# GpSimd's long adds behind the selections, and a reordered head, in a one-block vision tower

**Profile.** The page is one execution under the profiler, slowest core; times in us unless marked ns, Lnnn a source line. Parts: engine busy times, 40 slices in busy tenths (PEclk is TensorE's granted clock), DMA queues, the critical chain, the costliest instruction groups (busy, mean ns, idle before and its releaser), DMA issues.

```text
span 4906.6 us, 100851 instructions
## 1 busy us (share of the span) xinstructions
PE 4421.7 (90%) x27908; PEld 3580.4 (73%) x27908; DVE 4728.4 (96%) x23859; ACT 3142.3 (64%) x9261; POOL 2888.7 (59%) x5052
## 2 busy tenths in 40 slices
PE   5899999999999999999999999999999999999986
PEld 4777777777777777777777777777777777777764
DVE  2899999999999999999999999999999999999996
ACT  2666666666666666666666666666666666666653
POOL 3656656656556656556556566556566566566553
PEclk8899999999999999999999999999999999999996
DMA  4110111111101111111111101111101111111100
GB/s 96 20 23 12 23 16 19 23 22 13 23 14 22 23 18 18 23 13 22 23 14 22 23 12 23 23 12 23 23 12 23 23 12 23 21 14 23 14 3 4
DMA packets 164399, 99.43 MB, mean 20 GB/s; under 512 B 62642, under 2 KB 163356, under 8 KB 163612
## 3 DMA queue, kind: packets, MB, share of 16 engines
q1 hardware_dynamic: 163836, 92.98, 14.7%
HBM read 82.51 MB, written 9.63 MB: 19 GB/s over the span
## 4 chain that ended last, share of the span: by engine, by line
DVE 62%; PE 29%; issue 5%; ACT 3%; POOL 1%; SPq 1%; DMA 0%; POOLq 0%; DVEq 0%; ACTq 0%
DVE sc L1520 30%; DVE m L1516 26%; PE TOKB L365 8%; DVE z L1531 4%; PE PROJ L403 4%; PE AVB L526 3%; PE PROJ L413 2%; PE PTB L509 2%; PE MISC L537 2%; ACT x_side L793 1%; PE PROJ L497 1%; PE PROJ L437 1%; PE PROJ L440 1%; DVE mn L1531 1%; ACT x_side L802 1%
## 5 line engine op out<-in xcount | busy, mean ns | idle before, releaser
L1520 DVE MATCH_REPLACE8 sc<-m,sc 128x196 f32<-128x196 f32 x7104 | 2378.6, 338 | 0.0
L1516 DVE MAX8 m<-sc 128x8 f32<-128x196 f32 x7104 | 2162.3, 343 | 86.1 <-ACT xs L882 61.3
L1273 POOL TENSOR_TENSOR rv<-rs,mone 128x2 f32<-128x2 f32 (+1 forms) x608 | 422.1, 694 | 983.4 <-ACT z L890 983.4
L890 ACT ACTIVATE z<-z,mn 128x196 f32<-128x196 f32 x1184 | 533.7, 453 | 393.0 <-DVE mn L1531 390.6
L1265 POOL TENSOR_TENSOR xs<-xs,se 128x392 f32<-128x392 f32 x576 | 595.0, 1033 | 291.7 <-ACT xs L882 287.6
L365 PE MATMUL TOKB<-w_tok,xw 128*98 128x193 f32 x3072 | 656.5, 362 | 103.5 <-ACT ys L827 89.8
L365 PE MATMUL TOKB<-w_tok,x_side 128*98 128x193 f32 x3072 | 718.4, 377 | 0.0
L365 PEld LDWEIGHTS TOKB<-w_tok,x_side 128*98 128x98 f32 x3072 | 667.7, 305 | 49.7 <-issue 47.1
L365 PEld LDWEIGHTS TOKB<-w_tok,xw 128*98 128x98 f32 x3072 | 577.3, 256 | 165.2 <-issue 155.1
L403 PE MATMUL PROJ<-xnT,w_qkv 96*128 96x196 f32 x3072 | 582.3, 333 | 0.6 <-ACT xnT L844 0.6
L1276 POOL TENSOR_SCALAR z<-z,rv 128x196 f32<-128x196 f32 x1184 | 500.5, 435 | 60.6
(11 more groups left out here) (183 smaller groups left out, 7323.3 us busy)
## 6 DMA issues: line engine op xcount, KB each, us to landing
xw<-in_x SPq DMA_DIRECT2D x384, 182.0 KB
out_tokens<-o SPq DMA_DIRECT2D x64, 147.0 KB
xw<-in_x SPq DMA_DIRECT2D x384, 7.0 KB
w_tok<-in_wcorner SPq DMA_DIRECT2D x1, 2304.0 KB
ql<-qT SPq DMA_DIRECT2D x128, 6.0 KB, 1.9
w_qkv<-in_wqkv SPq DMA_DIRECT2D x1, 1728.0 KB
xw<-in_wcenter SPq DMA_DIRECT2D x1, 1152.0 KB
qT<-in_wqt SPq DMA_DIRECT2D x1, 576.0 KB
```

The lines of the kernel that those rows point to most:

```text
L890: last = A(z[i][:, j, :], z[i][:, j, :], ACT.Exp, bias=mn[i][:, j:j + 1], scale=-1.0, accum_out=rs[i][:, j:j + 1])
L1273: step(P.tensor_tensor(rv[i][:, 0:cols], rs[i][:, 0:cols], mone[:, 0:cols], ALU.pow), 1)
L1516: V.max(top[:, t, :], sc[i][:, j, :]).then_inc(steps, 1)
L1520: V.match_replace(out=sc[i][:, j, :], in_to_replace=top[:, t, :], in_values=sc[i][:, j, :], imm_value=-BIG).then_inc(steps, 1)
```

**Old kernel.**

- time, median of 3 runs: 4909.05 us (4908.81 to 4910.57)
- time of the profiled execution: 4908.37 us, span 4906.6 us
- busy in the span: VectorE 4728.4 us (96%), TensorE 4421.7 us (90%), ScalarE 3142.3 us (64%), GpSimd 2888.7 us (59%)
- VectorE's share of the chain that ended last: 62%
- VectorE busy in 0 to 200 us: 87.4 us
- VectorE busy in 200 to 4800 us: 4580.1 us of 4600
- VectorE busy in 4800 to 4907 us: 61.0 us

**Computes.**

```python
parts = [x] + [_shift2d(x, HALF * s[2], HALF * s[0]) for s in shifts]
patches = ...                                   # 196 tokens of 3840 values
h = ((patches - mu) * rsqrt(var + eps) * gamma + beta) @ W.T + b
# attention: 12 heads of 64, 196 tokens
dots = einsum('bhid,bhjd->bhij', q, k) * scale[None, :, None, None]
se = dots.mean(axis=1, keepdims=True)           # mean over the heads
dots = where(diag, -inf, dots)
_, idx = top_k(dots, int(n * 0.75))             # 147 of 196 are kept
dots = where(keep, dots, -inf) + se
attn = softmax(dots, axis=-1)
h = h + (attn @ v) @ w_out + b_out
# soft mixture of 8 experts with 4 slots each
logits = einsum('bmd,dnp->bmnp', l2norm(layernorm(h)), l2norm(slot_params) * scale)
D, C = softmax over tokens, softmax over slots
h = h + combine(C, gelu(D-mixed tokens @ W_down + b_down) @ W_up + b_up)
```

**Modification.** On GpSimd, `after_select(b, g)` waits until VectorE has finished the selection of group g of image b; calls of it now stand ahead of most of the long adds, and the order of the steps is another. The add of the attention's output bias leaves `norm1` and becomes a step of its own with its own semaphore. The lists of TensorE and ScalarE for a pair are reordered, with `up` and `combine` of an image one pair step earlier. In the head the small tables come first, the corner weights come in four pieces, the token product waits for the centring step by step, ScalarE scales wq in GpSimd's place, the product for the mean over the heads stands behind the first image's tokens, and the first scores stand behind two of the six q and k products.

```diff
             def after_select(b, g):
+                pool.wait_ge(selected, copied(b, g))
...
             # norm1
-                P.tensor_tensor(hb[n % 3][:], h[:], b_o[:], ALU.add).then_inc(xn_ready, 1)
+                last.then_inc(xn_ready, 1)
             # add_out_bias
+                P.tensor_tensor(hb[n % 3][:], h[:], b_o[:], ALU.add).then_inc(hb_ready, 1)
...
             # GpSimd, pair(b), a stretch of it
+                after_select(b, 2)
+                add_mean(b, 5)
+                normalise(b, 2)
+                norm1(b + 1)
                 mean2(b - 1)
+                add_out_bias(b + 1)
+                after_select(b, 3)
+                add_mean(b, 6)
+                normalise(b, 3)
                 norm2(b - 1)
+                after_select(b, 4)
+                add_mean(b, 7)
+                normalise(b, 4)
+                add_mean(b, 8)
                 sums4(b + 3, 0, 0)
                 sums4(b + 3, 0, 1)
+                after_select(b, 5)
                 sums2(b + 3, 0)
...
             # SyncE, head
+            sp.dma_start(bg_corner[:], bgcorner).then_inc(bg_load, 16)
+            sp.dma_start(bg_center[:], bgcenter).then_inc(bg_load, 16)
+            for c in range(CORNER_PARTS):
+                part = slice(c * STEPS // CORNER_PARTS, (c + 1) * STEPS // CORNER_PARTS)
+                sp.dma_start(w_tok[:, part, 0:DIM], wcorner[:, part, :]).then_inc(corner_load[c], 16)
+            sp.dma_start(w_center, wcenter).then_inc(center_load, 16)
...
             # TensorE, tokens
+                    if zero(n) and ic == 0:
+                        pe.wait_ge(centred, i + 1)
...
             # TensorE, head
-            pe.wait_ge(wq_scaled, 1)
-            ...                                  # 24 products into MISC (m_mm)
-            pe.wait_ge(init_dve, 3)
             tokens(0, 0, 2 * STEPS)
             mean_squares(0)
             pe.wait_ge(wload, 16 * LOADS)
-            pe.wait_ge(init_dve, 4)
+            pe.wait_ge(wq_scaled, 1)
+            ...                                  # 24 products into MISC (m_mm)
+            tokens(1, 0, INNER_STEPS)
             turn_tokens(0)
             qk(0, 0)
             qk(0, 1)
+            scores01(0, 0)
             qk(0, 2)
...
-            scores01(0, 0)
             vv(0, 0)
             vv(0, 1)
-            vv(0, 2)
-            vv(0, 3)
-            scores2(0, 2)
-            tokens(1, 0, 40)
+            tokens(1, INNER_STEPS, 32)
...
             # ScalarE, head
+            for p in range(PAIRS):
+                last_mul = nc.scalar.mul(wq_stage[:, p, :], wq_stage[:, p, :], qs[:, p:p + 1])
+            last_mul.then_inc(wq_scaled, 1)
...
             # GpSimd, head
+            pool.wait_ge(tok_load, 16 * TOK_LOADS)
+            P.tensor_scalar(qs[:], qs[:], -1.0, None, ALU.mult).then_inc(qs_negated, 1)
             pool.wait_ge(init_pool, 2)
-            pool.wait_ge(wload, 16 * LOADS)
-            step(P.tensor_scalar(qs[:], qs[:], -1.0, None, ALU.mult), 1)
-            for p in range(PAIRS):
-                last_scale = P.tensor_scalar(wq_stage[:, p, :], wq_stage[:, p, :], qs[:, p:p + 1], 1.0, ALU.mult, ALU.mult)
...
             # VectorE, head: the centring counts every step
+                    stt(out=w_tok[:, i, 0:DIM], in0=wsum[:], scalar=neg_cnt[:, i:i + 1], in1=w_tok[:, i, 0:DIM],
+                        op0=ALU.mult, op1=ALU.add).then_inc(centred, 1)
```

More of the change, by code:

```diff
@@ L67 @@
 QDMAS = 2
-TOK_LOADS, LOADS = 8, 15
+TOK_LOADS, LOADS = 5, 14
+CORNER_PARTS = 4
 def tiles_of(g):
@@ L230, in tower @@
         tok_view = TOKB[0:TC, 0:2 * (DIM + 2)].rearrange("p (i d) -> p i d", i=2)
-        tok_load, wload = sem("token_weights_loaded"), sem("weights_loaded")
+        tok_load, wload = sem("token_tables_loaded"), sem("weights_loaded")
+        bg_load, center_load = sem("beta_gamma_loaded"), sem("center_weights_loaded")
+        corner_load = [sem(f"corner_weights_loaded{i}") for i in range(CORNER_PARTS)]
+        centred, qs_negated = sem("centred"), sem("qs_negated")
         init_pool, init_dve, init_act, init_pe = sem("init_pool"), sem("init_dve"), sem("init_act"), sem("init_pe")
@@ L240, in tower @@
         pool_step = sem("pool_step")
-        dev1_done, xn_ready = sem("dev1_done"), sem("xn_ready")
+        dev1_done, xn_ready, hb_ready = sem("dev1_done"), sem("xn_ready"), sem("hb_ready")
         proj_mm, proj_out = sem("proj_mm"), sem("proj_out")
@@ L287, in _ @@
             sp.sem_inc(o_stored, 16)
-            for dst, src in ((w_tok[:, :, 0:DIM], wcorner), (bg_corner[:], bgcorner), (w_center, wcenter), (bg_center[:], bgcenter),
-                             (cnt[:], count), (cnt_sq[:], countsq), (pick[:], pickm), (tokb[:], tok_b)):
+            sp.dma_start(bg_corner[:], bgcorner).then_inc(bg_load, 16)
[4 more added lines that the diff above has]
+            sp.dma_start(w_center, wcenter).then_inc(center_load, 16)
+            for dst, src in ((cnt[:], count), (cnt_sq[:], countsq), (pick[:], pickm), (tokb[:], tok_b), (qs[:], qscale)):
                 sp.dma_start(dst, src).then_inc(tok_load, 16)
@@ L330, in _ @@
             load(0)
-            for dst, src in ((idf[:], ident), (dstage, diag), (slot_w[:], slotp), (qs[:], qscale), (b_o[:], attn_b),
+            for dst, src in ((idf[:], ident), (dstage, diag), (slot_w[:], slotp), (b_o[:], attn_b),
                              (wq_stage, wqt), (wk_stage, wkt), (w_qkv[:], wqkv), (dup[:], dupm), (w_o[:], wout), (fscale[:], ffn_scale),
@@ L535, in out_proj @@
                     pe.wait_ge(o_ready, m + 1)
+                    pe.wait_ge(hb_ready, m + 1)
                 for p in range(PAIRS):
@@ L618, in pair @@
             def pair(b):
-                up(b - 2)
+                turn_probs(b - 1, 7)
+                tokens(b + 1, 32, 36)
+                vv(b, 2)
+                scores2(b, 2)
+                vv(b, 3)
+                tokens(b + 1, 36, 40)
+                turn_probs(b - 1, 8)
                 tokens(b + 1, 40, 44)
-                combine(b - 2)
-                turn_probs(b - 1, 8)
+                attend(b - 1, 2)
                 scores01(b, 3)
-                attend(b - 1, 2)
                 tokens(b + 1, 44, 48)
-                out_proj(b - 1, 0)
                 turn_probs(b, 0)
@@ L630, in pair @@
                 scores2(b, 5)
+                out_proj(b - 1, 0)
+                turn_probs(b, 1)
                 out_proj(b - 1, 1)
                 tokens(b + 2, 0, 4)
-                turn_probs(b, 1)
                 scores01(b, 6)
-                tokens(b + 2, 4, 16)
+                tokens(b + 2, 4, 8)
+                turn_probs(b, 2)
+                tokens(b + 2, 8, 16)
                 turn_tokens(b + 1)
                 tokens(b + 2, 16, 20)
-                turn_probs(b, 2)
-                tokens(b + 2, 20, 24)
                 qk(b + 1, 0)
+                turn_probs(b, 3)
+                qk(b + 1, 1)
                 scores2(b, 8)
-                qk(b + 1, 1)
+                qk(b + 1, 2)
                 turn_xf(b - 1)
-                qk(b + 1, 2)
-                turn_probs(b, 3)
                 qk(b + 1, 3)
@@ L650, in pair @@
                 qk(b + 1, 5)
+                tokens(b + 2, 20, 24)
+                mean_left(b + 1)
                 scores01(b + 1, 0)
-                mean_left(b + 1)
+                mean_scores(b + 1)
+                turn_cd(b - 1)
+                turn_probs(b, 5)
                 tokens(b + 2, 24, 28)
[L654 to L657, removed]
+                mix(b - 1)
                 spread_mean(b + 1)
-                tokens(b + 2, 32, 36)
-                mix(b - 1)
+                down(b - 1)
                 scores_left(b + 1)
-                down(b - 1)
                 turn_probs(b, 6)
                 vv(b + 1, 0)
-                tokens(b + 2, 36, 40)
+                up(b - 1)
+                tokens(b + 2, 28, 32)
+                combine(b - 1)
                 vv(b + 1, 1)
-                up(b - 1)
-                tokens(b + 2, 40, 44)
-                combine(b - 1)
                 turn_probs(b, 7)
+                tokens(b + 2, 32, 36)
                 vv(b + 1, 2)
@@ L673, in pair @@
                 vv(b + 1, 3)
-                tokens(b + 2, 44, 48)
-                mean_squares(b + 2)
+                tokens(b + 2, 36, 40)
                 scores01(b + 1, 3)
                 turn_probs(b, 8)
+                tokens(b + 2, 40, 44)
                 turn_probs(b, LSLOT)
+                tokens(b + 2, 44, 48)
                 attend(b, 0)
-                tokens(b + 3, 0, 4)
+                mean_squares(b + 2)
+                scores2(b + 1, 5)
                 turn_probs(b + 1, 0)
                 attend(b, 1)
-                scores2(b + 1, 5)
-                tokens(b + 3, 4, 8)
+                tokens(b + 3, 0, 4)
                 attend(b, 2)
-                tokens(b + 3, 8, 12)
-                turn_tokens(b + 2)
                 scores01(b + 1, 6)
```

(262 more changed lines are left out.)

50 lines of the change are left out of this document (15 added, 35 removed).

**Predicted.** VectorE's selections were taken to bound the kernel. The forecast was 4909 - 75 (z) - 33 (head) - 3 (behind the last selection) = 4798 us, range 4760 to 4865 us.

**Effect.** Change in run time: -2.6%.

| | before | after |
|---|---|---|
| time, median of 4 runs | 4909.26 us (4908.81 to 4910.57) | 4783.19 us (4774.54 to 4791.81) |
| span of the profiled execution | 4906.6 us | 4773.3 us |
| VectorE busy, all | 4728.4 us | 4660.8 us |
| VectorE idle in 0 to 200 us | 112.6 us | 67.0 us |
| VectorE idle in 200 to 4700 us | 19.9 us | 1.3 us |

The ratio of the times is 0.9743 (95% interval 0.9719 to 0.9767). The four runs after lie in two places, two near 4775 us and two near 4791 us; the profile is one of the lower ones, so the differences of the profiles add up to 133.3 us and that of the medians to 126.1 us.

What follows compares the result with a forecast made beforehand.

Steps and rivals of the forecast that it cites:

- VectorE bounds the kernel: Whole kernel: VectorE's selections set the time, with VectorE busy for 4580 of 4600 us from 200 to 4800 us.
- a z that meets a GpSimd add: Operation building z: it and a GpSimd add exclude each other; one begun 0.42 us into an add took 0.82 us.
- The z gain: Operation building z: less stretching by GpSimd's adds, 60% of some 125 us excess on 1184 operations, 75 us saved.
- The head: Before the first selection: it starts near 68 instead of 104.85 us; counted as 33 us after waits and remaining gaps.
- Behind the last selection: End of the kernel, after the last selection: the earlier combine product saves about 3 us.
- The way to the other side: Later GpSimd adds and ScalarE copies feeding TensorE: new 2 us wait per image, 128 us, giving 4926 us; slower: 0.05.

**Why the prediction was right, and where it missed.**

The main cause of the 126 us is double. About 40 us are the head: with the new head alone the kernel took 4868.9 us. The other 86 us come from the pairs, and only from the new lists of steps and GpSimd's waits together: with the new head and the old lists it is 4868.9 us, with the new head, the new lists and no wait 4931.2 us, with all three 4783.2 us; the waits put into the kernel before, in the old order, made it 5031.4 us. In the trace these 86 us are two things: the operation that builds z out of two SBUF tensors is stretched less by GpSimd's adds (489.1 to 422.9 us over the span), and VectorE hardly waits inside the pairs any more (19.9 to 1.3 us between 200 and 4700 us).

- That VectorE bounds the kernel, and that a z that meets a GpSimd add waits for the add's end, was right. Of the 206 z of over 0.45 us in the trace of the kernel before, 205 end 0.21 to 0.23 us behind the end of a GpSimd instruction. The Trainium skill (SBUF — State Buffer, Who interferes with whom) says that a VectorE instruction with two SBUF inputs contends with a GpSimd instruction that reads SBUF, and calls the shared port pair an exclusive lock; the trace agrees (z 0.35 us alone, 0.82 us where it began 0.42 us into an add).
- The z gain was put at 75 us, 60% of an excess of 125 us. Measured: 66 us. The excess was near 118 us, as the mean over the span is 447 and not 454 ns, and 56% of it went. The size was near, but the reasoning counted the waits alone and not what the new order does at z. Without the waits the new order is worse at z than the old one (486 against 447 ns), and the waits are worth 148 us in it, 110.5 of them at z.
- The head was put at 33 us: a first selection 37 us earlier, less some 4 us for more waits behind it. The first selection came 33.5 us earlier (68 us was forecast, 71.3 us measured). The first image's tokens ended at 53.5 and not at 48 us: they began 3.9 us behind the centring's start, and their first 24 products took 6.79 us, against 4.23 us for the like 24 of the second half. VectorE's gaps behind the first selection shrank instead, from 25.3 to 14.4 us: 45.6 us less idle time in the first 200 us, and 40 us in the time of the head alone.
- Missing from the sum were VectorE's waits inside the pairs, 18.7 us. They went with the new lists: with the old lists and the new head the waits for the slot logits (the scores of the mixture's slots) stay, 19 inside the pairs; with the new lists and no wait on GpSimd there is none for them, but 47.1 us of waits for the left-over scores (one tile in a pair of images) instead.
- Behind the last selection 3 us were forecast; the idle time there fell by 1.4 us.
- The errors, 9 us too much at z and some 13 and 19 us too little at the head and inside the pairs, cancel in part, and that is luck: the forecast of 111 us in all stood 22 us from the 133.3 us of the profiles, and its 4798 us 15 us from the median of 4783 us.
- The way to the other side, a new wait of VectorE of 2 us that late adds on GpSimd bring, exists, but in another way than was named: where one wait of GpSimd was missing. With the wait between the scalings of the second layer norm and the add behind them left out, VectorE waited 24 times, 30.4 us in all, for the left-over scores, and the kernel took 4830.2 us. With the waits put into the old order VectorE waited 222.7 us for slot logits and left-over scores between 200 and 4700 us; that late adds bring these waits is not shown.

Open is why the runs of the changed kernel lie at 4775 and 4791 us; the slower two had the higher mean granted clock (0.964 and 0.965 against 0.955 and 0.957), so a lower clock is not the reason. Open too is what each of the other 17 waits is worth, and which moves in the lists of TensorE, ScalarE and GpSimd took away the waits for the slot logits.

**What to carry to other kernels.**

Where VectorE is full, look at the spread of each of its operations, not at the mean alone: a median of 347 and a mean of 454 ns pointed to a second engine in the way. Delaying that engine by a semaphore can cost more than it gives, so waits and the order of the steps have to be changed together, and each wait is judged by where the steps now stand: either change alone lost time here (the waits in the old order 5031 us against 4909, the new order without waits 4931 us against 4869).

**What the runs showed of the hardware.**

A z that was caught during GpSimd's two scalings did not come in between these and the add when GpSimd had no wait ahead of that add: it began some 0.42 us before the add and ended 0.22 us behind it, after 1.63 to 1.66 us, in all 31 cases of the kernel without waits. With a wait put ahead of this add alone, all 31 such z took 0.34 to 0.36 us, and the two scalings 1.32 to 1.42 us instead of 0.99 us. Why the add decides it, though it begins behind z, is open. And a z stretched by 1.3 us costs more than itself: behind it stood a gap of 2.2 us on TensorE, some 7 us at a granted clock of 0.50, and 25 us after the z VectorE waited again; with no waits on GpSimd this chain stands in 30 pairs, with the one wait kept in none.
